# The second product of each 64x64 section in the other half of the partitions

**Profile.** How to read it: one execution, slowest core, us unless ns; L and a number is a source line. 1 busy time by engine, 2 the same in 40 slices (tenths; PEclk the granted TensorE clock), 3 DMA queues, 4 the chain that set the end, 5 groups by cost and what they waited for, 6 DMA issues and landing times.

```text
span 2585.2 us, 78722 instructions
## 1 busy us (share of the span) xinstructions
PE 2510.6 (97%) x23918; PEld 2131.3 (82%) x23918; DVE 2101.2 (81%) x5343; ACT 1550.6 (60%) x5335; POOL 1692.1 (65%) x4565
## 2 busy tenths in 40 slices
PE   4799999999999999999999999999999999999996
PEld 3688888888888888888888888888888888888885
DVE  3788888888888888888888888888888888888888
ACT  1566666656666666666666666666666666666662
POOL 0676666666666666666666666666666666666664
PEclk9999999999999999999999999999999999999998
DMA  3221121211212121121212112121211212121121
GB/s 127 44 52 40 39 54 40 50 44 35 52 43 50 43 47 41 41 50 44 47 42 52 37 44 48 42 52 39 54 36 42 52 39 52 42 50 40 39 50 39
DMA packets 406620, 120.89 MB, mean 47 GB/s; under 512 B 307065, under 2 KB 384713, under 8 KB 406345
## 3 DMA queue, kind: packets, MB, share of 16 engines
q1 hardware_dynamic: 401992, 103.76, 18.1%
q10 hardware_dynamic: 4608, 16.91, 2.0%
HBM read 71.35 MB, written 44.90 MB: 45 GB/s over the span
## 4 chain that ended last, share of the span: by engine, by line
PE 96%; DVE 2%; issue 1%; ACT 0%; DMA 0%; POOL 0%; SPq 0%; POOLq 0%; DVEq 0%; ACTq 0%
PE bank L338 20%; PE bank L332 14%; PE bank L356 11%; PE bank L422 10%; PE bank L344 10%; PE bank L495 9%; PE bank L458 4%; PE bank L385 4%; PE bank L398 3%; PE bank L414 3%; PE bank L487 2%; PE bank L449 2%; PE bank L466 2%; PE bank L386 1%; PE bank L305 1%
## 5 line engine op out<-in xcount | busy, mean ns | idle before, releaser
L942 POOL TENSOR_TENSOR prod<-lanes,tl 32x14 f32<-32x14 f32 (+6 forms) x1820 | 517.8, 285 | 142.5
L946 POOL TENSOR_TENSOR tl<-tl,prod 32x14 f32<-32x14 f32 (+6 forms) x1820 | 500.5, 275 | 142.6
L338 PE MATMUL bank<-xw,wh 128*128 (+1 forms) x2096 | 534.5, 397 | 15.5 <-issue 7.9
L338 PEld LDWEIGHTS bank<-xw,wh 128*128 128x128 f32 x2096 | 374.5, 189 | 88.5 <-issue 10.7
L740 DVE SCALAR_TENSOR_TENSOR cv<-bank,wh,cv 128x256 f32<-128x256 f32 x786 | 366.6, 480 | 59.0 <-ACT cv L563 49.7
L563 ACT ACTIVATE ckq<-bank,wh 128x256 f32<-128x256 f32 x262 | 124.0, 473 | 403.4 <-PE bank L338 403.4
L740 DVE SCALAR_TENSOR_TENSOR ckq<-bank,wh,ckq 128x256 f32<-128x256 f32 x786 | 354.4, 479 | 6.8 <-ACT ckq L563 2.1
L932 POOL TENSOR_TENSOR tl<-lanes,cst 32x256 f32<-32x256 f32 x130 | 108.9, 838 | 320.0 <-DMA lanes<-m_rows 320.0
L344 PE MATMUL bank<-state,kq 128*128 128x256 f32 x1024 | 275.9, 392 | 0.0
L917 POOL TENSOR_TENSOR gm<-gr,cst 128x512 f32<-128x512 f32 x131 | 167.1, 1275 | 164.0 <-DVE os L820 110.0
L422 PE MATMUL bank<-xw,wh 128*128 (+1 forms) x1048 | 260.9, 390 | 0.0
(11 more groups left out here) (132 smaller groups left out, 5983.7 us busy)
## 6 DMA issues: line engine op xcount, KB each, us to landing
gr<-g_rows SPq DMA_DIRECT2D x132, 256.0 KB, 3.2
m_rows<-mp SPq DMA_DIRECT2D x130, 256.0 KB, 2.3
mp<-cst SPq DMA_DIRECT2D x1040, 4.0 KB, 1.8
tu<-from_lanes SPq DMA_DIRECT2D x1032, 8.0 KB, 1.7
wh<-wall ACTq DMA_DIRECT2D x16, 776.0 KB, 4.3
from_lanes<-tl SPq DMA_DIRECT2D x258, 32.0 KB
lanes<-m_rows SPq DMA_DIRECT2D x130, 32.0 KB, 1.9
wo<-wout ACTq DMA_DIRECT2D x16, 256.0 KB, 2.6
```

The source lines that it names most:

```text
L338: last = nc.tensor.matmul(bank(g, NB, WIN), w[:, n, k, :], xw[:, cx, k, :, :], start=k == 0, stop=k == KT - 1)
L942: nc.gpsimd.tensor_tensor(part, bc(lanes[:, j, j + 1:], 2, j), bc(tl[:, 0, j, 0:j], 1, n), ALU.mult).then_inc(g_step, 1)
L946: nc.gpsimd.tensor_tensor(tl[:, 0, j + 1:, 0:j], tl[:, 0, j + 1:, 0:j], part, ALU.subtract).then_inc(g_step, 1)
```

**Starting point.**

| | before |
|---|---|
| median of 3 runs, us | 2587.12 (2586.91 to 2587.25) |
| profiled execution, us | 2587.5 |
| its span, us | 2585.2 |
| granted TensorE clock, mean | 0.995 |
| TensorE busy | 2510.6 us, 97% |
| VectorE busy | 2101.2 us, 81% |
| ScalarE busy | 1550.6 us, 60% |
| GpSimd busy | 1692.1 us, 65% |

**Task.**

```python
def step(state, inp):                       # for each of 1024 tokens, 2 batches, 32 value heads
    q_t, k_t, v_t, g_t, b_t = inp
    state = state * jnp.exp(g_t)[..., None, None]
    kv_mem = jnp.einsum('bhkv,bhk->bhv', state, k_t)
    delta = (v_t - kv_mem) * b_t[..., None]
    state = state + k_t[..., None] * delta[..., None, :]
    out = jnp.einsum('bhkv,bhk->bhv', state, q_t)
    return (state, out)
```

**Patch.** The products of a section were issued as one kind at a time: both halves of the partitions (rows 0 to 63 into output rows 0 to 63, rows 64 to 127 into output rows 64 to 127), then both halves of the second kind into other columns of the same bank. Now the second kind goes crosswise (rows 0 to 63 into output rows 64 to 127 and the reverse) into another bank, bank 0 or 5. The reads move the halves back: the copy into `nn` becomes three ScalarE instructions, the add into `vn` three VectorE instructions, and the copies of the squares are split. Some waits move with the banks.

```diff
-                def tiles(g, done, *products):
+                def quarters(own, other, done, straight, crossed):
                     for u in range(U):
-                        for n, left, right in products:
-                            for h in halves:
-                                last = nc.tensor.matmul(ps[g % 8][h, HB * (U * n + u):HB * (U * n + u + 1)],
-                                                        left(u, h), right(u, h), start=True, stop=True)
+                        at = slice(HB * u, HB * (u + 1))
+                        for g, (left, right), to in ((own, straight, halves), (other, crossed, halves[::-1])):
+                            for h, o in zip(halves, to):
+                                last = nc.tensor.matmul(ps[g][o, at], left(u, h), right(u, h), start=True, stop=True)
                     last.then_inc(done, 1)
...
                     pe.wait_ge(d_on, m3 + 1)
-                    pe.wait_ge(a_n, m3 + 1)
+                    pe.wait_ge(d_vn, m3 + 1)
                     times_state(5, 0, p_ks)
 
                     pe.wait_ge(in_x, 16)
                     pe.wait_ge(d_vn, m3 + 1)
                     pe.wait_ge(d_kd, m1)
+                    pe.wait_ge(d_acc, m3 + 1)
                     top = halves[0]
                     for u in range(U):
                         for h in halves:
                             nc.tensor.matmul(ps[1][h, HB * u:HB * (u + 1)], vn[h, 1, u], vn[h, 0, u], start=True, stop=True)
-                        last = nc.tensor.matmul(ps[1][top, HB * (U + u):HB * (U + u + 1)], vn[top, 0, u], vn[top, 1, u],
+                        last = nc.tensor.matmul(ps[6][HB:P, HB * (U + u):HB * (U + u + 1)], vn[top, 0, u], vn[top, 1, u],
                                                 start=True, stop=True)
...
-                    pe.wait_ge(a_xt, m3 + 1)
-                    pe.wait_ge(d_acc, m3 + 1)
+                    pe.wait_ge(a_x1, m3 + 1)
...
+                    pe.wait_ge(d_og, m3 + 1)
                     units(11, p_y, lambda u: uf[:, u, 0:P], lambda u: dl[:, u])
...
-                    tiles(13, p_n, (0, lambda u, h: mp[h, r2, u, 0, h], lambda u, h: tu[h, e2, 0, u]),
-                          (1, lambda u, h: tu[h, e2, 0, u], lambda u, h: mp[h, r2, u, 0, h]))
+                    quarters(5, 0, p_n, (lambda u, h: mp[h, r2, u, 0, h], lambda u, h: tu[h, e2, 0, u]),
+                             (lambda u, h: tu[h, e2, 0, u], lambda u, h: mp[h, r2, u, 0, h]))
...
-                    wait(pe, d_og, m3 + 1)
                     pe.wait_ge(a_n, m2 + 1)
-                    tiles(16, p_sq, (0, lambda u, h: nn[h, 0, u], lambda u, h: tu[h, e2, 1, u]),
-                          (1, lambda u, h: nn[h, 1, u], lambda u, h: nn[h, 0, u]))
+                    quarters(0, 5, p_sq, (lambda u, h: nn[h, 0, u], lambda u, h: tu[h, e2, 1, u]),
+                             (lambda u, h: nn[h, 1, u], lambda u, h: nn[h, 0, u]))
...
-                    planes = uf[top].rearrange("p u (n c) -> p n u c", n=3)[:, 0::2]
-                    copy(planes, part(1, top, 0, 2).rearrange("p (n u c) -> p n u c", n=2, u=U), p_x, a_xt, m3)
+                    copy(uf[top, :, P:P + HB], by_unit(part(6, low, 1, 2)), p_x, a_x1, m3)
+                    copy(uf[top, :, 0:HB], by_unit(part(1, top, 0, 1)), p_x, a_xt, m3)
...
-                    copy(nn[:].rearrange("p n u c -> p (n u c)"), bank(13), p_n, a_n, m2, -1.0)
+                    act.wait_ge(p_n, m2 + 1)
+                    nc.scalar.activation(nn[:, 0].rearrange("p u c -> p (u c)"), bank(5, 1, HB * U)[:, 0], ACT.Copy, scale=-1.0)
+                    nc.scalar.activation(nn[top, 1].rearrange("p u c -> p (u c)"), part(0, low, 0, 1), ACT.Copy, scale=-1.0)
+                    nc.scalar.activation(nn[low, 1].rearrange("p u c -> p (u c)"), part(0, top, 0, 1), ACT.Copy,
+                                         scale=-1.0).then_inc(a_n, 1)
...
                     dve.wait_ge(p_sq, m3 + 1)
-                    nc.vector.tensor_tensor(vn[:].rearrange("p n u c -> p (n u c)"),
-                                            tu[:, r3 % 2, 1:3].rearrange("p n u c -> p (n u c)"), bank(16), ALU.add).then_inc(d_vn, 1)
+                    nc.vector.tensor_tensor(vn[:, 0], tu[:, r3 % 2, 1], bank(0, U, HB), ALU.add)
+                    for h, o in ((slice(0, HB), slice(HB, P)), (slice(HB, P), slice(0, HB))):
+                        last = nc.vector.tensor_tensor(vn[h, 1], tu[h, r3 % 2, 2], bank(5, U, HB)[o], ALU.add)
+                    last.then_inc(d_vn, 1)
```

More of the change, by code:

```diff
@@ L140, in build @@
             "k q v0 v1 z ks qs n sq x w xo y py up qkt vt kk ot wo").split())
-        a_tap, a_thz, a_thkq, a_thv, a_n, a_xt, a_xl, a_w, a_xo, a_o1, a_y, a_ss, a_sso, a_dec, a_vt = (
-            sem("act_" + n) for n in "tap thz thkq thv n xt xl w xo o1 y ss sso dec vt".split())
+        a_tap, a_thz, a_thkq, a_thv, a_n, a_x1, a_xt, a_xl, a_w, a_xo, a_o1, a_y, a_ss, a_sso, a_dec, a_vt = (
+            sem("act_" + n) for n in "tap thz thkq thv n x1 xt xl w xo o1 y ss sso dec vt".split())
         (d_cvk, d_cvq, d_cv0, d_cv1, d_kq, d_v, d_z, d_dl, d_vn, d_o, d_s, d_tq, d_rec, d_bp,
@@ L438, in body @@
                         pe.wait_ge(zeroed, 16 * NBLK * (m2 + 1))
-                    tiles(13, p_n, (0, lambda u, h: mp[h, r2, u, 0, h], lambda u, h: tu[h, e2, 0, u]),
-                          (1, lambda u, h: tu[h, e2, 0, u], lambda u, h: mp[h, r2, u, 0, h]))
+                        wait(pe, d_og, m3 + 1)
+                    quarters(5, 0, p_n, (lambda u, h: mp[h, r2, u, 0, h], lambda u, h: tu[h, e2, 0, u]),
+                             (lambda u, h: tu[h, e2, 0, u], lambda u, h: mp[h, r2, u, 0, h]))
                 if do3:
```

**Effect.** New time over old: 1.0159, so slower.

| | before | after |
|---|---|---|
| median, us | 2587.01 (4 runs, beside the changed kernel) | 2627.81 (2626.85 to 2631.01, 4 runs) |
| ratio, 95% interval | | 1.0159 (1.0146 to 1.0171) |
| span of the profiled execution, us | 2585.2 | 2624.8 |
| TensorE busy, us | 2510.6 | 2382.1 |
| VectorE busy, us | 2101.2 | 2154.4 |

The change made the kernel 41 us slower, about 0.32 us for each of the 128 slots, although TensorE has 128 us less to do. The granted clock stayed at 0.994, which is its upper level of 2.4 GHz.

What follows compares the result with a forecast made beforehand. TensorE and VectorE were taken to alternate as the limit; per slot +1.35 (later state product) - 0.5 - 0.35 (shorter bursts) = +0.5 us, times 128 slots 64 us, giving 2650 us, range 2600 to 2700.

Steps and rivals of the forecast that it cites:

- largest term: State product, made to wait for `vn`, starts near 1302.7 instead of 1301.38 us: 1.35 us later per slot.
- VectorE's train is as tight as TensorE: Steady loop: VectorE works without idle time from `os` to `vn`; squares start only 0.2 us after `vn`.
- The warning: Argument against the change: state product must wait for `vn`, which becomes three instructions; 1.35 us later per slot.
- The bursts of 64x64 products lose about half, 0.5 us: Blocks with other output halves overlap, so each burst (squares 1.07 us, L356 1.08 us) loses about 0.5 us.
- 0.35 us of the one ahead of `ys` counts: L356 burst ahead of `ys`: only 0.35 us counted as saved, because the copy of `ys` then ends last.
- the third burst: Burst ahead of the state product's wait for `vn`: its saving is lost in that wait.
- The state product starts 1.35 us later: `vn` in three instructions takes about 1.15 us, ends near 1302.6; 0.1 us TensorE restart; product starts near 1302.7, not 1301.38.
- The other side: VectorE's train moves forward, all three bursts count: 1.5 against 1.35 us, 0.15 us a slot, 2568 us; chance of faster 0.14.
- The sum: Net per slot 1.35 - 0.5 - 0.35 = +0.5 us, times 128 slots: 64 us; 2650 us predicted.

**Why the prediction was right, with its largest term too large.**

The main cause of the 41 us is that the product with the state was put behind VectorE's add to `vn`, because its PSUM bank now holds half of what that add reads. With this half in a bank of its own and all else of the change kept, the kernel took 2560.65 us instead of 2627.81, faster than the 2588.42 before. With the wait alone added to the kernel before, it took 2643.70.

Below, the train is VectorE's work in a slot from `os`, its add behind the products with `ys`, to the start of `vn`. Averages are over the slots of a trace.

- **VectorE's train is as tight as TensorE.** Nearly right. The prediction read one slot, in which the squares started only 0.2 us after `vn`. Over all slots of that trace it was 0.52 us, against 0.11 us in the kernel with the half in a bank of its own, where the squares follow `vn` directly. By this estimate the train had about 0.4 us to spare on average, and TensorE set the slot: with the train cut to 6.78 us by a shorter GpSimd operation the kernel before took 2585.59 us against 2587.29, no difference clear of noise. Nor was the train without idle time; in the slot read VectorE waited 0.19 us in it for ScalarE. The warning was right all the same: the wait and the longer `vn` exceeded what there was to spare. It came from the timeline; TensorE's 97% busy share alone says that shorter products pay.
- **The bursts of 64x64 products lose about half, 0.5 us, and 0.35 us of the one ahead of `ys` counts.** Right: the squares fell from 1.07 to 0.62 us and the burst ahead of `ys` from 1.08 to 0.75, together 0.78 us a slot. From the state product to the next `os` it was 0.70 us less, since that product itself takes a little longer after its wait (1.10 against 1.02 us). Within a burst the pace doubled: four matmul instructions took 0.06 us instead of 0.12. The Trainium skill, in "TensorEngine Tiling (Array Packing)", Key Properties, says that the tiles of a divided array work independently; this trace agrees for blocks that share input rows and differ in output rows, by those two paces. The change put these blocks into two banks as well, and no run separates the two.
- **What the third burst saves is lost in the wait.** Right: the burst to `vn` shrank like the others, and TensorE stood idle for `vn` ahead of the state product, 1.1 us a slot on average.
- **The state product starts 1.35 us later.** This is the term that was too large: it was 1.02 us. (Its own figures add up to 1.31.) Two parts of it were near but too small: `vn` in three instructions took 1.28 us (1.15 forecast), because the two over 64 rows took 0.85 us, each as long as the one over 128 rows (0.41), and the three ran one after the other; and TensorE started 0.15 us behind it (0.1 forecast, a figure for which no row was given). What was too large came from the slot that was read. There the state product began 0.74 us ahead of the end of `vn`; on average it was 0.44. And the train, taken as rigid, became 0.17 us shorter on average, 7.03 to 6.86. Both have one main source: `bp`, an operation on 128x4 elements, had been held until the end of a GpSimd operation, for the longest time in the slot read (0.76 us) and 0.46 us on average; in the changed kernel it no longer met that operation and took 0.16.
- **The other side, by which VectorE's train moves forward and all three bursts count (2568 us).** It did not come about so; the train started earlier by what the burst ahead of `ys` gave, which the sum had counted already, and the third burst gave nothing.
- **The sum.** Forecast +1.35 - 0.5 - 0.35 = +0.5 us a slot, 2650 us; found +1.02 - 0.70 = +0.33 us on average, 2627.81 us measured, 0.32 us a slot. That it came out below the forecast was in part luck: no small operation was held. Held in every slot, as in the kernel with the half in a bank of its own, where this was worth 66 us, the changed kernel would by that estimate have taken 2694 us, near the upper end of the range.

The rival, that ScalarE's three copies into `nn` cost the time, fell: with these copies moved to the end of ScalarE's slot the kernel took 2621.88 us, 6 of the 41 us, and the kernel that was faster than before keeps them where the change had put them. That the three-part add costs by itself is shown only together with the wait: both, without crossed products, took 2770.82 us, 127 above the wait alone, and half of that is again a small operation held by GpSimd.

Open: why the GpSimd operation met `bp` in one kernel, other operations of 128x4 elements (`wk`, `tq`) in others, and none in the change. The phase between the two engines may decide it, but nothing here controlled that. A kernel that keeps the whole GpSimd operation but moves it off VectorE's small ones was not tried.

**What to carry to other kernels.**

Before a change moves results to another PSUM bank, list who writes that bank next: a product that was free to run may be tied to a reader that it had nothing to do with. Here the choice between bank 5 and bank 7 was worth 67 us, more than the change's loss. When two engines alternate as the limit, sum the slot along the path that passes from one to the other; a saving ahead of a wait that stays is worth nothing. And read a train's length and its spare time over many slots: the one slot read here was 0.26 us above the average of 7.03 us, and the forecast took over the difference.

**What the runs showed of the hardware.**

VectorE's small operations on two tensors of the on-chip memory were held by GpSimd's 32x256 multiplication `tl`, the last operation of its block inverse, until it ended. Three different operations on 128x4 elements show it, each in the kernel where it began inside that multiplication. In the kernel before, `bp` ended at 1316.85 us and `tl` at 1316.82; with half of the second burst in a bank of its own, `wk` at 1322.08 and `tl` at 1322.05; with the wait and the three-part add alone, `tq` at 1303.76 and `tl` at 1303.73. Each took 0.76 to 0.78 us instead of 0.16 to 0.18. In these three traces the small operation took over 0.3 us 113, 122 and 125 times, and each time it ended 0.02 to 0.03 us behind `tl`. With the multiplication cut to 32x16, `wk` took 164 ns on average instead of 710. A VectorE operation with one operand in PSUM was not held: in the kernel with the wait alone, the four updates of `state` took 1.11 us while `tl` ran, as long as in the kernel before, where they were done by the start of `tl` (1314.86 to 1315.97 us, `tl` from 1315.98).

```profile
1324.77 1.11 DVE L792 SCALAR_TENSOR_TENSOR state<-state,si,bank 128x128 f32<-128x128 f32 x4
```

```profile
1324.89 0.86 POOL L951 TENSOR_TENSOR tl<-tl,cst 32x256 f32<-32x256 f32 x1
```

The first row is from VectorE's timeline of that kernel, the second from GpSimd's. The Trainium skill states this rule in "SBUF — State Buffer", Who interferes with whom: a VectorE instruction with two inputs in SBUF contends with a GpSimd instruction that reads SBUF, and the later one waits for the whole of the earlier. These rows agree. Such a hold cost nothing that could be told from noise in the kernel before (2585.59 us without it against 2587.29, ratio 0.9995) and 66 us in the kernel with the bank of its own (2494.19 against 2560.65): what counts is whether the train that it lengthens sets the slot.

A VectorE add over half of the rows was no shorter: in the changed kernel the adds to `vn` of 64x256 elements took 420 ns on average, the one of 128x256 elements 414 ns. To cut an evacuation by rows therefore added 0.60 us a slot here (1.28 against 0.68 us).
